# Early-fusion block on one core: norm, transposes and weight split moved from the attention phase into the last token batch

## The chip, the cores and the metric

The kernel runs on 1 core of one Trainium2 chip. The metric is device time in microseconds (us); lower is better. Engines: PE is TensorE (PEld its weight load), DVE is VectorE, ACT is ScalarE, POOL is GpSimd, SP is SyncE, which issues the transfers.

## What is computed

Three stages on 8 batches of 512 tokens, to which 32 text rows are added (544 rows of 192 values):

```
h = einsum(sin and cos of 2*pi * x * 2^band, W)      # token stage: 3456 features per token
h = concat([h, txt])                                  # 544 rows
h = h + attention(layernorm(h), w_qkv, w_o)           # 12 heads of 64
h = h + soft_moe(layernorm(h), phi, w1, b1, w2, b2)   # 4 experts, 256 slots each, hidden 768
```

All of it is float32. `layernorm` has no weights: rows minus mean, over the root of variance plus 1e-5. The expert stage makes logits of all rows against 1024 slots, one softmax over rows (dispatch) and one over slots (combine), runs each expert on its slots and adds the combined result to h.

## The kernel before

The kernel is three blocks, `tok_phase`, `attn_phase`, `ffn_phase`, called one after the other by `early_fusion_kernel`. A block ends on all engines before the next begins, and each allocates its own tiles in SBUF and PSUM. The residual rows `h` of all batches stay in SBUF, 5 tiles per batch (four of 128 rows, one of 32).

**Token phase.** A loop over 8 batches; in it 15 units (5 chunks of the input channels, three units each). VectorE makes the turns of a unit (L145 to L164: four or five instructions), ScalarE their sines (L183, L186, or L190 in the last chunk), PE multiplies with the weights (L228): 16 matmuls per full unit, 8 in the three units of the last chunk; each is two passes on PE. Features, turns and PSUM have three slots, so that ScalarE may make the features of unit u once PE is through with unit u - 3. ScalarE copies the four PSUM tiles of a batch to `h` (L199). SyncE loads weights and the first batch at the start, and then each next batch chunk by chunk as the chunks come free (L122). GpSimd does nothing. ScalarE's code already has the last batch's end outside the loop (L208, L209); PE's and VectorE's loops run over all 8 batches (L215, L136).

**Attention.** Matmuls run on float32r, which is why each operand is split in a high part (a rounding copy on ScalarE) and a low part (difference, on VectorE). Before the loop over batches:

- SyncE loads the Q/K/V weights in two halves into a staging view of `at_prob` and w_o (L485 to L487).
- GpSimd writes the identity, constants and zeroes of padding (L518 to L530); ScalarE, VectorE and PE wait for the identity and for all zeroes (`ident_ok` 6, `zero_ok` 5).
- VectorE and GpSimd do the layer norm of batch 0 (L263 sums, L268 moments, L274 and L276 inverse root on GpSimd, L282 normalised rows `hn`); PE transposes them in two groups of five (L739), ScalarE copies (L562), VectorE subtracts (L652, L655). The second group on PE waits for the first subtraction.
- ScalarE and VectorE split the weights (L617, L619, L706, L708), `w_lo`; PE waits for it.
- PE makes Q and K of heads 0 and 1 (L775, ten matmuls each), ScalarE copies (L576), VectorE subtracts (L670), and SyncE stacks the parts with ten small copies (four Q L496, four K L501, two K low L505). The first score matmul (L786) waits for them.

In the loop each engine runs through an order written out by hand (`ATTN_STAGES`). It holds the next batch's layer norm (steps LS, LM, LA) and transposes. In the last batch "the next" is batch 0 again (`(b + 1) % NB`), so at the end of attention `hn` holds the normalised rows of batch 0 after attention; nothing reads them. GpSimd adds part of the output to `h` (L544).

**Experts.** The prologue does the same once more: constants and identity on GpSimd (L1035 to L1043), layer norm of batch 0 (L1128), transposes (L1248), loads of phi, w1, b1, b2, w2 in that order on SyncE (L1012 to L1018) into staging views of `ff_logit` and `ff_comb`, splits on ScalarE (L1065 to L1069) and VectorE (L1140 to L1148). ScalarE's split of w1 waits for both w1 loads (`w1_in` 32). Then VectorE zeroes two parts of the padding of `logit` (L1150, L1151), and ScalarE enters its loop once `w_lo` is 6. PE starts the logits (L1240) when phi is split (`w_lo` 2), but has PSUM slots for four only until ScalarE takes the logits out.

## Time and profile before

| | us |
|---|---|
| median of 3 runs | 2633.57 |
| lowest to highest | 2631.47 to 2634.07 |
| the profiled execution, its own time | 2631.46 |
| its span on the core | 2629.7 |
| PE busy (93% of the span) | 2452.1 |
| DVE busy (67%) | 1772.1 |
| ACT busy (56%) | 1475.7 |
| POOL busy (9%) | 237.4 |

The times in rows are counted from the start of the span. A matmul's duration holds its latency, and matmuls overlap: the distance between two starts is what one costs in a row of many. The granted clock of PE (PEclk) is 1.00 at full speed and 0.50 at half. The idle time in brackets is that of the engine before the instruction, with what ended it.

### The profile page before, as it was taken

How to read it: one execution, taken by the hardware profiler on the slowest of the kernel's cores; microseconds unless marked ns; L12 is line 12 of the kernel's file. 1: busy time of each engine (PE TensorE's matmuls, PEld its weight loads, DVE VectorE, ACT ScalarE, POOL GpSimd, SP SyncE). 2: the span in 40 equal slices, each digit the busy share in tenths (PEclk: the TensorE clock that was granted, in tenths of full speed). 3: DMA queues.
4: the chain of work that ended last, by engine and by line, in shares of the span. 5: the costliest groups of instructions: out<-in, count | busy, mean ns of one | idle time of the engine just before them, and what ended most of it. 6: DMA issues, size and time to landing. Idle time of an engine off the chain costs nothing. (4 is left out here: it accounts for less than half of the span.)

```text
span 2629.7 us, 50583 instructions
## 1 busy us (share of the span) xinstructions
PE 2452.1 (93%) x16424; PEld 2242.0 (85%) x16424; DVE 1772.1 (67%) x3347; ACT 1475.7 (56%) x3125; POOL 237.4 (9%) x371
## 2 busy tenths in 40 slices
PE   8999999977999989898998989989689999999999
PEld 8999999976888888787887888888668987898788
DVE  8988888845767767676676767767565345535543
ACT  4444444425767767676776767767554344435442
POOL 0000000010111111111011111111110001001100
PEclk9999999987999999999999999999899999999999
DMA  3000000012212222121222212222300000000000
GB/s 120 20 20 20 16 20 20 8 54 57 60 44 57 53 56 65 45 65 44 59 50 53 61 41 64 50 59 65 128 1 7 6 0 6 6 6 0 6 6 6
DMA packets 52332, 100.43 MB, mean 38 GB/s; under 512 B 9264, under 2 KB 13872, under 8 KB 50864
## 3 DMA queue, kind: packets, MB, share of 16 engines
q1 hardware_dynamic: 52144, 98.11, 14.5%
q8 instruction: 95, 1.56, 0.3%
q14 instruction: 93, 0.76, 0.1%
HBM read 26.49 MB, written 3.34 MB: 11 GB/s over the span
## 5 line engine op out<-in xcount | busy, mean ns | idle before, releaser
L228 PE MATMUL tok_acc<-tok_w,tok_feat 128*128 128x192 f32 x3456 | 565.1, 327 | 10.1 <-ACT tok_feat L183 10.1
L228 PEld LDWEIGHTS tok_acc<-tok_w,tok_feat 128*128 128x128 f32 x3456 | 563.6, 191 | 11.3 <-issue 10.1
L677 DVE TENSOR_REDUCE at_negmax<-at_slot 128x1 f32<-128x544 f32 (+1 forms) x480 | 341.9, 712 | 137.2 <-PE at_slot L787 132.8
L684 DVE TENSOR_TENSOR at_pt_l<-at_bank,at_pt_h 128x512 fp32r<-128x512 f32 (+3 forms) x672 | 363.8, 554 | 76.9 <-ACT at_pt_h L589 67.2
L582 ACT ACTIVATE at_prob<-at_slot,at_negmax 128x544 f32<-128x544 f32 (+1 forms) x480 | 341.0, 711 | 130.3 <-DVE at_negmax L677 129.2
L589 ACT ACTIVATE at_pt_h<-at_bank 128x512 fp32r<-128x512 f32 (+3 forms) x672 | 317.4, 488 | 108.0 <-PE at_bank L808 90.4
L808 PE MATMUL at_bank<-at_ident,at_prob 128*128 128x128 f32 (+1 forms) x1920 | 294.0, 275 | 36.2 <-DVE at_pt_l L684 35.3
L786 PE MATMUL at_slot<-at_k_s,at_q_s 128*128 128x272 f32 (+1 forms) x960 | 292.4, 323 | 25.2 <-issue 16.4
L808 PEld LDWEIGHTS at_bank<-at_ident,at_prob 128*128 128x128 f32 (+1 forms) x1920 | 205.3, 131 | 75.0 <-issue 64.2
L820 PE MATMUL at_o<-at_pt_h,at_v_s 128*128 128x272 f32 x960 | 264.9, 301 | 0.0
L544 POOL TENSOR_TENSOR h<-at_scaled,h 128x192 f32 (+1 forms) x288 | 162.7, 593 | 1122.1 <-ACT at_scaled L609 1122.1
L787 PE MATMUL at_slot<-at_k_z,at_q_s 128*128 128x272 f32 (+1 forms) x960 | 260.3, 290 | 0.0
L822 PE MATMUL at_o<-at_pt_l,at_v_s 128*128 128x272 f32 x960 | 251.7, 288 | 0.0
L183 ACT ACTIVATE tok_feat<-tok_turn 128x1024 f32<-128x1024 f32 x96 | 101.5, 1058 | 232.7 <-PE tok_acc L228 209.6
L786 PEld LDWEIGHTS at_slot<-at_k_s,at_q_s 128*128 128x128 f32 (+1 forms) x960 | 167.7, 175 | 48.2 <-issue 18.4
L156 DVE SCALAR_TENSOR_TENSOR tok_turn<-tok_x,tok_freq,tok_whole 128x512 f32<-128x512 f32 x240 | 169.7, 749 | 46.0 <-ACT tok_feat L186 25.0
L820 PEld LDWEIGHTS at_o<-at_pt_h,at_v_s 128*128 128x128 f32 x960 | 180.8, 188 | 2.8 <-DVE at_pt_l L684 1.7
L822 PEld LDWEIGHTS at_o<-at_pt_l,at_v_s 128*128 128x128 f32 x960 | 181.2, 189 | 0.0
L787 PEld LDWEIGHTS at_slot<-at_k_z,at_q_s 128*128 128x128 f32 (+1 forms) x960 | 168.3, 175 | 4.2
L836 PE MATMUL at_slot<-at_wo,at_o_s 128*128 128x192 f32 x768 | 142.9, 329 | 11.0 <-ACT at_o_s L593 6.4
L1210 DVE TENSOR_TENSOR ff_y<-ff_slot,ff_b 128x192 f32<-128x192 f32 x64 | 19.9, 352 | 173.2 <-PE ff_slot L1320 173.2
L836 PEld LDWEIGHTS at_slot<-at_wo,at_o_s 128*128 128x128 f32 x768 | 122.5, 190 | 16.4 <-issue 8.0
(177 smaller groups left out, 4457.5 us busy)
## 6 DMA issues: line engine op xcount, KB each, us to landing
at_k_s<-at_qk_h SPq DMA_DIRECT2D x196, 136.0 KB, 2.4
at_q_s<-at_qk_h SPq DMA_DIRECT2D x98, 136.0 KB, 2.3
at_q_s<-at_q_l SPq DMA_DIRECT2D x98, 136.0 KB, 2.4
at_k_z<-at_k_l SPq DMA_DIRECT2D x98, 136.0 KB, 2.4
tok_x<-in_x_dram SPq DMA_DIRECT2D x40, 256.0 KB, 2.7
tok_w<-in_w_tok_dram SPq DMA_DIRECT2D x4, 1152.0 KB, 9.6
out_dram<-h SPq DMA_DIRECT2D x8, 384.0 KB, 2.7
at_prob<-in_w_qkv_dram SPq DMA_DIRECT2D x2, 1152.0 KB, 6.3
```

What stands on the lines that cost most here:

```text
L156: dve.scalar_tensor_tensor(turn[:, s, jj, :], x[:, c, :], freq[:, j:j + 1], whole[:, jj, :], ALU.mult, ALU.subtract).then_inc(turn_ok.sem, 1)
L228: last = pe.matmul(acc[t][:, 0:D], feat[:, s, kind, jj, t * P:(t + 1) * P], w[:, k, :], start=(k == 0), stop=(k == NKU - 1))
L582: act.activation(prob[0:tq, n % 2, i, :].rearrange("p (a n) -> p a n", a=2), slot_view(slot_of[step], tq, HALF), ACT.Exp, bias=negmax[0:tq ...
L589: last = act.activation(dst, src, ACT.Copy)
L677: dve.tensor_reduce(negmax[0:tq, n, i:i + 1], slot_view(slot_of[step], tq, HALF), AXXY, ALU.max, negate=True).then_inc(max_ok.sem, 1)
L684: last = dve.tensor_tensor(dst, src, high.bitcast(F32), ALU.subtract)
L786: pe.matmul(slot[0:tq, a, 0:HALF], q_s[:, par, e, q], k_s[:, par, e, k], start=True, stop=False)
L787: last = pe.matmul(slot[0:tq, a, 0:HALF], q_s[:, par, e, q], k_z[:, par, e, k], start=False, stop=True)
L808: last = pe.transpose(bank[0:kw, t * P:(t + 1) * P], prob[:, n % 2, t, (i - 1) * P:(i - 1) * P + kw], ident[:, :])
L820: pe.matmul(o_ps[:, a, 0:HALF], v_s[:, t, n, :], pt_h[:, t, q], start=(t == 0), stop=False)
L822: last = pe.matmul(o_ps[:, a, 0:HALF], v_s[:, t, n, :], pt_l[:, t, q], start=False, stop=(t == NTILE - 1))
L836: last = pe.matmul(dst, o_s[:, rows], wo[:, n, :], start=True, stop=True)
```

## The change

The identity, the `hn` rows and the layer norm's small tiles become tiles of the whole kernel (`Rows`); the split operands of attention, the two PSUM slots and the semaphores of the prologue go into `Lead`, which token phase and attention share.

- Token phase: GpSimd writes the identity and constants at the start. SyncE loads the first half of the Q/K/V weights into its own staging tile behind the token weights, the second half behind the last batch's tokens, once the first is split. PE's and ScalarE's last batch stands outside the loop. ScalarE rounds the weights (before unit 2 and before unit 8 of the last batch), GpSimd subtracts. VectorE, through with its last unit, does the layer norm of batch 0 (the inverse root on GpSimd); PE transposes the rows between unit 13 and unit 14 of the last batch; ScalarE copies and VectorE subtracts.
- Attention starts with PE's first projection. SyncE loads w_o only, and no longer waits for GpSimd's zeroes; of `k_z` GpSimd zeroes only the halves that no copy fills; the engines wait for the zeroes before the loop over batches.
- Experts: no layer norm, identity or constants for it; PE transposes at once the rows that attention left in `hn`. The zeroing of `logit`'s padding goes from VectorE to GpSimd, with that of `comb`, behind the weight split.

```diff
+class Rows:
+        self.ident = sb("ident", [P, P])
+        self.hn = sb("hn", [P, NTILE, 2 * P])
...
+class Lead:
+        self.x0h, self.x0l, self.x1s = (sb(n, [P, N], F32R) for n in ("at_x0h", "at_x0l", "at_x1s"))
+        self.w0h, self.w0l, self.w1h, self.w1l = (
+            sb(n, [P, W3], F32R) for n in ("at_w0h", "at_w0l", "at_w1h", "at_w1l"))
+        self.slots = [ctx.enter_context(nc.psum_tensor(f"at_slot{i}", [P, 2, 512], F32)) for i in range(2)]
...
@@ tok_phase, sync @@
+            sp.dma_start(stage[:, :], w0_d).then_inc(lead.w_in[0], 16)
             with sp.Fori(0, NB - 1) as b:
...
+            sp.wait_ge(lead.w_lo, 1)
+            sp.dma_start(stage[:, :], w1_d).then_inc(lead.w_in[1], 16)
@@ tok_phase, gpsimd (new) @@
+            pool.wait_ge(lead.w_hi, 1)
+            pool.tensor_tensor(lead.w0l[:, :], stage[:, :], lead.w0h[:, :].bitcast(F32),
+                               ALU.subtract).then_inc(lead.w_lo, 1)
+            pool.wait_ge(lead.w_hi, 2)
+            pool.tensor_tensor(lead.w1l[:, :], stage[:, :], lead.w1h[:, :].bitcast(F32),
+                               ALU.subtract).then_inc(lead.w_lo, 1)
+            ln.scale(pool, -1)
@@ tok_phase, vector, behind the loop @@
+            acc_out.wait(dve, 0, 4)
+            ln.whole(dve, -1, 0)
+            lead.tr_h.wait(dve, -1, 1)
+            dve.tensor_tensor(lead.x0l[:, :], lead.flat(0)[:, 0:N], lead.x0h[:, :].bitcast(F32),
+                              ALU.subtract).then_inc(lead.tr_l.sem, 1)
...
@@ tok_phase, scalar @@
-            units(NB - 1, range(2, NU))
+            act.wait_ge(lead.w_in[0], 16)
+            act.activation(lead.w0h[:, :], stage[:, :], ACT.Copy).then_inc(lead.w_hi, 1)
+            units(NB - 1, range(2, 8))
+            act.wait_ge(lead.w_in[1], 16)
+            act.activation(lead.w1h[:, :], stage[:, :], ACT.Copy).then_inc(lead.w_hi, 1)
+            units(NB - 1, range(8, NU))
+            for m in range(2):
+                act.wait_ge(lead.pro_full, m + 1)
+                act.activation((lead.x1s if m else lead.x0h)[:, :], lead.flat(m)[:, 0:N],
+                               ACT.Copy).then_inc(lead.tr_h.sem, 1)
             copy_out(NB - 1)
@@ tok_phase, tensor @@
+            def lead_rows():
+                ln.hn_ok.wait(pe, -1, NTILE)
+                for m in range(2):
+                    for t in range(NTILE):
+                        last = pe.transpose(lead.flat(m)[:, t * P:(t + 1) * P], rows.hn[:, t, m * P:(m + 1) * P],
+                                            rows.ident[:, :])
+                    last.then_inc(lead.pro_full, 1)
...
                     last.then_inc(feat_used.sem, 1)
+                    if final and u == NU - 2:
+                        lead_rows()
+            with pe.Fori(0, NB - 1) as b:
+                batch(b)
+            batch(NB - 1, True)
@@ attn_phase, tensor @@
-            run(PRO[:2], -1)
-            pe.wait_ge(w_lo, 2)
+            pe.wait_ge(lead.w_lo, 2)
             run(PRO[2:], -1)
-            pe.wait_ge(w_in[2], 16)
+            pe.wait_ge(zero_ok, 7)
+            pe.wait_ge(wo_in, 16)
@@ attn_phase, gpsimd @@
-            pool.memset(k_z[:, :, :, :].bitcast(F32), 0.0).then_inc(zero_ok, 1)
+            pool.memset(k_z[HD:P, :, 0, :].bitcast(F32), 0.0).then_inc(zero_ok, 1)
+            pool.wait_ge(zero_ok, 1)
+            pool.memset(k_z[0:HD, :, 1, :].bitcast(F32), 0.0).then_inc(zero_ok, 1)
...
@@ ffn_phase, gpsimd @@
-            ln.scale(pool, -1)
+            pool.wait_ge(w1_in, 32)
+            pool.wait_ge(w_lo, 4)
+            pool.memset(logit[:, NTILE - 1, :], 0.0).then_inc(w_lo, 1)
+            pool.memset(comb[:, NTILE - 1, :], 0.0).then_inc(w_lo, 1)
@@ ffn_phase, vector @@
-            ln.start(dve, True)
+            ln.start(dve, False)
...
-            ln.whole(dve, -1, 0)
...
-            dve.wait_ge(w_lo, 4)
-            dve.memset(logit[NT:2 * NT, NTILE - 1, :], 0.0).then_inc(w_lo, 1)
-            dve.memset(logit[2 * NT:P, NTILE - 1, :], 0.0).then_inc(w_lo, 1)
```

## Rows read from the trace of the kernel before

**Rows 1.** The page's costliest group, then windows (busy time of each engine, PEclk, DMA)

```profile
L228 PE MATMUL tok_acc<-tok_w,tok_feat 128*128 128x192 f32 x3456 | 565.1, 327 | 10.1 <-ACT tok_feat L183 10.1
...
575.24:577.80 2.56, 0.00 (x0) 0.00 (x0) 0.00 (x0) 0.36 (x2) 1.69 (x7) 1.00 0.28 58
577.90:599.88 21.98, 2.61 (x11) 1.87 (x11) 10.85 (x24) 5.27 (x4) 4.86 (x7) 0.50 0.37 155
612.77:618.84 6.07, 6.07 (x22) 6.07 (x23) 1.38 (x3) 1.68 (x4) 0.00 (x0) 0.50 0.00 0
```

**Rows 2.** Timeline of the first seam (start, us, engine, line, operation, [idle before])

```profile
574.30 1.30 ACT L199 ACTIVATE h<-tok_acc 128x192 f32<-128x192 f32 x4 [5.58 <-PE tok_acc L228]
575.99 0.34 SPq L485 DMA_DIRECT2D at_prob<-in_w_qkv_dram  x1
581.42 1.39 DVE L263 BATCH_NORM_STATS2 at_stats<-h 128x6 f32<-128x192 f32 x5 [24.74 <-POOL at_o_s L530]
587.84 1.30 PE L739 MATMUL at_slot<-at_ident,at_hn 128*128 128x128 f32 x5 [12.60 <-DVE at_hn L282]
597.27 2.55 DVE L708 TENSOR_TENSOR at_w1l<-at_prob,at_w1h 128x2304 fp32r<-128x2304 f32 x1
599.88 0.59 PE L775 MATMUL at_slot<-at_x0h,at_w0h 128*128 128x272 f32 x1 [7.79 <-DVE at_w1l L708]
602.55 0.62 ACT L576 ACTIVATE at_qk_h<-at_slot 128x544 fp32r<-128x544 f32 x1 [5.77 <-PE at_slot L775]
603.98 0.59 PE L775 MATMUL at_slot<-at_x0h,at_w0h 128*128 128x272 f32 x1 [1.47 <-DVE at_q_l L670]
607.30 2.38 SPq L501 DMA_DIRECT2D at_k_s<-at_qk_h  x4
612.77 0.59 PE L786 MATMUL at_slot<-at_k_s,at_q_s 128*128 128x272 f32 x1 [6.16 <-DMA at_k_z<-at_k_l]
```

**Rows 3.** Warm PE: line L739 (ns min/median/max), a later projection's first and last matmul

```profile
L739 PEld LDWEIGHTS at_slot<-at_ident,at_hn x90: 139/141/231, 587.8 to 1853.8; 128*128 128x128 f32 x90
...
850.16 0.40 PE L775 MATMUL at_slot<-at_x0h,at_w0h 128*128 128x272 f32 x1 [0.28 <-ACT at_prob L582]
...
851.40 0.29 PE L775 MATMUL at_slot<-at_x1s,at_w1l 128*128 128x272 f32 x1
```

**Rows 4.** Timeline: last token batch's unit 8 and end; ScalarE's weight copy

```profile
536.27 1.06 ACT L183 ACTIVATE tok_feat<-tok_turn 128x1024 f32<-128x1024 f32 x1 [3.10 <-PE tok_acc L228]
...
555.45 1.22 DVE L164 SCALAR_TENSOR_TENSOR tok_turn<-tok_turn 64x1024 f32<-64x1024 f32 x1
...
592.64 2.12 ACT L617 ACTIVATE at_w0h<-at_prob 128x2304 fp32r<-128x2304 f32 x1
```

**Rows 5.** GpSimd: groups by form, timeline beside VectorE, VectorE's L965 (ns min/median/max)

```profile
L544 POOL TENSOR_TENSOR h<-at_scaled,h 128x192 f32 x192 | 110.1, 595 | 1122.1 <-ACT at_scaled L609 1122.1
...
1933.50 3.26 POOL L965 TENSOR_SCALAR ff_disp<-ff_disp,ff_rd 128x544 f32<-128x544 f32 x2 [8.50 <-DVE ff_rd L959]
...
1935.14 1.00 DVE L965 TENSOR_SCALAR ff_disp<-ff_disp,ff_rd 128x544 f32<-128x544 f32 x1
...
L965 DVE TENSOR_SCALAR ff_disp<-ff_disp,ff_rd x40: 502/504/996, 1923.1 to 2561.1; 128x544 f32<-128x544 f32 x40
```

**Rows 6.** Second seam: timeline, the second w1 load's landing (KB, us), GpSimd's zeroing by form

```profile
1885.86 0.43 SPq L1015 DMA_DIRECT2D ff_comb<-in_w1b_dram  x1
...
1892.74 2.37 PE L1248 MATMUL ff_slot<-ff_ident,ff_hn 128*128 128x128 f32 x10 [10.81 <-DVE ff_hn L282]
...
1897.56 2.75 ACT L1068 ACTIVATE ff_w0h<-ff_logit 128x3072 fp32r<-128x3072 f32 x1
...
1911.19 0.91 DVE L1151 MEMSET ff_logit<- 64x1024 f32 x1 [0.27 <-issue]
...
ff_comb<-in_w1b_dram SPq DMA_DIRECT2D x1, 1536.0 KB, 11.2
...
L1041 POOL MEMSET ff_comb<- 128x1024 f32 x1 | 1.0, 955 | 0.0
```

More of the change, by code:

```diff
@@ L62, in wait, with __init__, sb, flat @@
         eng.wait_ge(self.sem, it * self.per + (self.per + k))
-def tok_phase(nc, sem, h, aps):
-    x_d, w_d, f_d, txt_d = aps
+class Rows:
+    def __init__(self, nc, ctx, sem, h):
+        def sb(name, shape, dt=F32):
+            return ctx.enter_context(nc.sbuf_tensor(name, shape, dt))
+        self.ident = sb("ident", [P, P])
+        with nc.sbuf_tensor("ff_hn_l", [P, NTILE, 2 * P], F32R) as turns:
+            self.hn_l = turns
+        self.hn = sb("hn", [P, NTILE, 2 * P])
+        self.stats = sb("ln_stats", [P, NTILE, 6])
+        self.mv = sb("ln_mv", [P, NTILE, 2])
+        self.rstd = sb("ln_rstd", [P, 3, NTILE])
+        self.ident_ok = sem("ident_ok")
+class Lead:
+    def __init__(self, nc, ctx, sem, h, rows):
+        def sb(name, shape, dt=F32):
+            return ctx.enter_context(nc.sbuf_tensor(name, shape, dt))
+        self.rows = rows
+        self.x0h, self.x0l, self.x1s = (sb(n, [P, N], F32R) for n in ("at_x0h", "at_x0l", "at_x1s"))
+        self.w0h, self.w0l, self.w1h, self.w1l = (
+            sb(n, [P, W3], F32R) for n in ("at_w0h", "at_w0l", "at_w1h", "at_w1l"))
+        self.slots = [ctx.enter_context(nc.psum_tensor(f"at_slot{i}", [P, 2, 512], F32)) for i in range(2)]
+        self.w_in = [sem(f"at_w_in{i}") for i in range(2)]
+        self.w_hi, self.w_lo = sem("at_w_hi"), sem("at_w_lo")
+        self.ln = LayerNorm(sem, "at_ln", h, rows.hn, rows.stats, rows.mv, rows.rstd)
+        self.tr_h, self.tr_l = Tally(sem("at_tr_h"), 2), Tally(sem("at_tr_l"), 2)
+        self.taken = sem("at_taken")
+        self.pro_full = sem("at_pro_full")
+    def flat(self, m):
+        return self.slots[m][:, :, :].rearrange("p a n -> p (a n)")
+def tok_phase(nc, sem, h, lead, aps):
+    x_d, w_d, f_d, txt_d, w0_d, w1_d = aps
+    rows, ln = lead.rows, lead.ln
     NU = CH * 3
@@ L168, in _ @@
                         dve.sem_inc(x_used.sem, 1)
+            dve.wait_ge(rows.ident_ok, 5)
+            dve.wait_ge(txt_in, 16)
+            acc_out.wait(dve, 0, 4)
[3 more added lines that the diff above has]
+                              ALU.subtract).then_inc(lead.tr_l.sem, 1)
+            lead.tr_h.wait(dve, -1, 2)
+            dve.tensor_tensor(lead.x1s[D1:P, :], lead.flat(1)[D1:P, 0:N], lead.x1s[D1:P, :].bitcast(F32),
+                              ALU.subtract).then_inc(lead.tr_l.sem, 1)
         @block.scalar
@@ L214, in _, with batch @@
             acc_ok.start(pe)
-            with pe.Fori(0, NB) as b:
+            def lead_rows():
[5 more added lines that the diff above has]
+                    last.then_inc(lead.pro_full, 1)
+            def batch(b, final=False):
                 k = 0
@@ L372, in ps @@
             return ctx.enter_context(nc.psum_tensor(name, shape, F32))
[L373 to L380 removed]
+        ident, hn = lead.rows.ident, lead.rows.hn
+        x0h, x0l, x1s = lead.x0h, lead.x0l, lead.x1s
+        w0h, w0l, w1h, w1l = lead.w0h, lead.w0l, lead.w1h, lead.w1l
         wo = sb("at_wo", [P, NH, D])
@@ L422, in attn_phase @@
             sem("at_pool_added"), 3 * NH)
-        taken = sem("at_taken")
-        pro_full = sem("at_pro_full")
+        taken, pro_full = lead.taken, lead.pro_full
         block = ctx.enter_context(nc.Block())
@@ L550, in _ @@
                 s.start(act)
-            tr_h.start(act, 2)
             proj_h.start(act, 2)
-            act.wait_ge(ident_ok, 6)
-            act.wait_ge(zero_ok, 5)
             def run(order, b):
@@ L1126, in _ @@
             tr_l.start(dve, 2)
-            dve.wait_ge(const_ok, 8)
-            ln.whole(dve, -1, 0)
+            dve.wait_ge(const_ok, 2)
             def low(b, u):
@@ L1341, in early_fusion_kernel @@
         h = ctx.enter_context(nc.sbuf_tensor("h", [P, NB * NTILE, D], F32))
-        tok_phase(nc, sem, h, (x_d, wtok_d, f_d, txt_d))
-        attn_phase(nc, sem, h, (w0_d, w1_d, wo_d))
-        ffn_phase(nc, sem, h, (phi0_d, phi1_d, w1a_d, w1b_d, b1_d, w2_d, b2_d, out_d))
+        rows = Rows(nc, ctx, sem, h)
+        with ExitStack() as early:
+            lead = Lead(nc, early, sem, h, rows)
+            tok_phase(nc, sem, h, lead, (x_d, wtok_d, f_d, txt_d, w0_d, w1_d))
+            attn_phase(nc, sem, h, lead, wo_d)
+        ffn_phase(nc, sem, h, rows, (phi0_d, phi1_d, w1a_d, w1b_d, b1_d, w2_d, b2_d, out_d))
 def laid_out(x, txt, freq, w_tok, w_qkv, w_o, phi, w1, b1, w2, b2):
```

93 lines of the change are left out of this document (25 added, 68 removed).

## The prediction, made before the changed kernel was run

> **What bounds the kernel now.** I read the page's groups first: TensorE (PE) works at the token product for 565.1 us [rows 1] of the 575.24 until its end, and the kernel's other stages are paced by it too, so a change counts where PE stands still. The longest such places are the two seams between phases, which the change rewrites, so I read both as timelines, then the windows for PE's granted clock.
>
> First seam, token phase to attention. PE's last token matmul ends at 587.84 − 12.60 = 575.24 us; the first score matmul starts at 612.77 [rows 2]. In these 37.5 us PE does ten transposes and two Q/K projections. The order is a chain: GpSimd's constants and zeroes, the layer norm on VectorE (from 581.42), transposes (587.84), their splits, the weight split (until 597.27 + 2.55 = 599.8), projections at 599.88 and 603.98, the SyncE copies that stack K, the scores [rows 2]. PE is at half clock (granted 0.50, which is 1.2 GHz) from before 577.90 until behind the first scores, and until 577.80, while it had already been idle for 2.56 us, at full clock (2.4 GHz) [rows 1].
>
> Second seam, attention to experts: layer norm again before the transposes at 1892.74; then the expert weights are split and VectorE zeroes a padding until 1911.19 + 0.91 = 1912.1, for which all of ScalarE's further work waits [rows 6].
>
> **The change, part by part.**
>
> *Constants, layer norm, transposes and their splits, weight split: out of the first seam.* From the block's start (SyncE issues at 575.99) to the first projection at 599.88 lay 23.9 us [rows 2]. What is left is the entry into the block. I take 0.4 us from the last token copy to the first projection: that copy ends at 574.30 + 1.30 = 575.60, and SyncE's first issue stood 0.39 behind it [rows 2]. PE's own entry with nothing to wait for is not in the trace; bounds 0.2 and 1.4 us.
>
> *What goes under the token phase instead.* On PE, ten transposes ahead of the last unit's matmuls: warm, one weight load every 0.14 us [rows 3], so 1.4 us, all on the path, since PE is full there. PE ends at 576.65, and the last copy, 0.36 behind it as before, at 577.0.
>
> On ScalarE, two weight copies of 2.12 us (as in the old seam [rows 4]) and two of the transposes, each under a third of that. ScalarE sits idle 3.10 us before each unit's features [rows 4] and works a unit ahead of PE, so these cost nothing. The second copy stands before unit 8, whose features start at 536.27 [rows 4], in that very gap. Without the gap it would cost 2.1 us at most. The splits' copies after unit 14 run beside PE's last 2.6 us.
>
> On VectorE the norm's chain took 587.84 − 581.42 = 6.4 us with GpSimd's two small steps. VectorE is through with the last unit at 555.45 + 1.22 = 556.67 [rows 4]. A batch is 565.1 / 8 = 70.6 us on PE (432 passes) [rows 1], so the last one starts at 504.6, and a full unit of 32 passes is 5.2 us. PE asks for the rows before the last unit, of 16 passes: 2.6 us before 575.24, at 572.6. Norm done at 563.1: 9.5 us in hand.
>
> On GpSimd two subtractions of 128x2304. It has none of that size. Its 128x192 addition takes 0.595 us [rows 5]; twelve times the columns gives 7.1 us, the upper bound if nothing interferes; VectorE's own 2.55 us [rows 2] is the lower. I take 7.1, from GpSimd's own row. Where both engines work, VectorE's scaling took 1.00 us against a median 0.504, while GpSimd was at 3.26 us for two [rows 5]. Doubled, GpSimd needs 14.2 each. First subtraction from about 507.4 (batch start 504.6, some 0.7 of the last token copies, weight copy) to 522 at worst. Second from 535.5 to 550 at worst, before the norm asks GpSimd at 557. Nothing late.
>
> By the Trainium skill ("GPSIMD Engine Reference", Key points) GpSimd shares its SBUF interfaces with VectorE and contends with instructions in a two-port mode or with two SBUF inputs. That speaks against this change, as the token work's VectorE instructions are of just these kinds, and the row above agrees. Even VectorE standing still through the whole second subtraction, 7.1 us, eats no more than the 9.5 in hand, so by the rule the sum stays, and only the late-norm rival gains weight.
>
> On SyncE's queue: the first weight load now stands behind the token loads and the text, before the second batch's token loads, which are wanted only after some 70 us; cost nothing. The second waits for GpSimd behind the last token load; nothing else queues behind it but the end. The 1152 KB of w_o are still issued first in attention, now alone; the stack copies stand behind them in the queue. The 1536 KB load landed 11.2 us after issue with 2.5 MB ahead of it [rows 6]; alone, at that pace of some 4 MB in 11 us, w_o takes 3 to 5 us and is through by 583.
>
> *The first projections at full clock.* Cold, the first ran from 599.88, ScalarE's copy started at 602.55: 2.67 us. Warm, ten matmuls go from 850.16 to 851.40 + 0.29 = 851.69, 1.53 us [rows 3], so 1.6 to the copy. PE has been idle only 0.8 us, and at the old seam the clock still stood after 2.56 us [rows 1]. Then:
> 577.4 first projection; 579.0 copy; +1.43 (602.55 to 603.98) 580.4 second projection; 582.0 its copy; 582.7 K ready to stack. SyncE is then still issuing the four Q copies (from 580.5; four K issues took 2.38 us [rows 2], so Q's end near 583.0). K issues start at 583.0. From there to the first score took 612.77 − 607.30 = 5.47 us [rows 2]: first score 588.5.
> GpSimd's zeroes in attention, some 4,960 columns at 0.955 us per 1024 [rows 6], take 4.6 us; from 577.4 they are over by 583, under the stacking. If that cover went, they would cost at most their own length.
>
> Gain at the first seam: 612.77 − 588.5 = 24.3 us. Bounds: both projections cold adds 1.1 and, partly under SyncE, 0.8; entry +1.0; so 21.4. Early entry gives 24.5. Behind the first score PE ran cold for 6.07 us [rows 1]. I leave it alike. It could be shorter (all warm: 3.0 us gained) or 3 us longer (1.5 lost).
>
> *Second seam.* The norm goes, and the transposes move from 1892.74 to about 1885. This looks like 8 us, but ScalarE's expert weight copies also wait for the load: issued at 1885.86, landing 11.2 us later, 1897.06; the copy started at 1897.56 [rows 6]. So 0.4 us is left there. The logits start earlier and wait longer. The two memsets on VectorE (0.91 each, the second at 1911.19, with gaps of 0.27) become two on GpSimd (0.955 for 128x1024, nearly the same instruction [rows 6]), back to back: 2.1 against 2.5 us, gain 0.4. Together 0.8; bounds −0.5 (GpSimd waking late) and +2.
>
> **Sum:** 24.3 + 0.8 = 25.1 us. The profiled execution took 2631.46, so 2606.4; it is 2.1 us under the median of the runs shown, 2633.57, which gives 2608.5. I forecast 2608.
>
> **The rivals.**
> *A. Rows late.* GpSimd and VectorE delay each other by more than the 9.5 us, and PE stands before the last unit. For it: the doubled row. Against it: the slack, worked out above. A delay of 12 to 16 us costs 3 to 6: 2611 to 2614. 7%.
> *B. Slower than before: ScalarE held at the second weight load.* It waits, in order, for a load that waits for GpSimd's first subtraction; behind it are unit 8's features. PE wants them at 504.6 + 8 × 5.2 = 546.2. Before that lie 1.06 of features, 2.12 of copy [rows 4] and the load, taken as long as the slow larger one of [rows 6], 11.2. So GpSimd must be done by 531.8, 24 us after its start: it decides from 10.6 ns a column, over three times the row's 3.1. To eat all 25 us it would need 49.5 us (21.5 ns a column), and 57 us makes 2641. Only a much slower path for the rounded output type could do that; no row shows one. 2%.
> *C. The second seam pays in full.* If the weight loads weren't the limit, some 7 us more: 2601. The landing row speaks against it; the issue time does not move. 3%.
> *D. The overlap doesn't do what it says: the norm stays behind the last token matmul,* because unrolling the last batch costs PE a stop, or some wait binds the norm to its end. Only the weight split (a copy of 2.12 and two subtractions of 2.55, 7 us), the constants (575.99 to 581.42, 5.4 us) and perhaps the warm clock (1.9) would be won: 12.4 to 14.3 us off the median, 2619 to 2621. The loop's turns show no stop on PE as they are. 5%.
>
> **How the numbers follow.** Forecast 83%. Its own range: gains 21.4 to 28, 2603.5 (28 off the lower, profiled time) to 2612. Adding A: 2603.5 to 2613. C and D stay outside, with part of the forecast's scatter. A measurement can tell about 0.2%, 5.3 us, from no change: all but B and a fraction of D's extremes are faster. Faster 0.97, same 0.01, slower 0.02.
>
> **What would show it.** Right: PE's tokens end 1.4 us later, ten transposes before the last unit with no wait; first score 11 to 13 us behind the last token matmul; the first projection 1.6 us from its start to its copy (2.7 if cold); no 12.6 us wait on the normalised rows; GpSimd's subtractions 7 to 14 us; in the second seam PE's transposes right at the block's start, ScalarE's weight copy at the landing of the load, and logits resumed less than 1.5 us earlier. Wrong: PE idle in the last token batch, the stacking copies landing behind w_o, or PE waiting on GpSimd's zeroes.

## The result, and the profile after

The changed kernel takes 2603.6 us (median of 4 runs, 2602.8 to 2604.3) against 2633.8 (4 runs, 2631.5 to 2635.0): a ratio of 0.988, 95% interval 0.987 to 0.990, some 30 us less. The forecast was 2608.0, range 2603.5 to 2613.0: the direction was right, but the gain is about a fifth larger than the 25.1 us of the sum. The median stands at the range's lower edge, and the ratio, applied to the 2633.57 us that the forecast started from, gives 2603.0, just below it. The profiled execution took 2603.36 us.

The token product is unchanged (565.0 us), then three windows answer to [rows 1]: TensorE's stop before the first projection, the two projections, and the stretch behind the first score. Columns: window, length, then PE, PEld, DVE, ACT, POOL busy, PEclk, DMA share, GB/s.

```profile
L321 PE MATMUL tok_acc<-tok_w,tok_feat 128*128 128x192 f32 x3456 | 565.0, 327 | 9.9 <-ACT tok_feat L258 9.9
```

```profile
575.90:577.32 1.42, 0.00 (x0) 0.03 (x1) 0.00 (x0) 0.36 (x2) 0.79 (x1) 1.00 0.00 0
577.32:583.00 5.68, 3.99 (x20) 3.46 (x20) 0.72 (x1) 0.80 (x2) 3.78 (x7) 0.78 0.85 267
588.97:594.20 5.23, 5.23 (x19) 5.23 (x20) 0.72 (x1) 1.52 (x4) 0.00 (x0) 0.51 0.00 0
```

The first seam, as a timeline of the changed kernel:

```profile
566.10 2.64 DVE L382 TENSOR_SCALAR hn<-h,ln_mv,ln_rstd 128x192 f32<-128x192 f32 x10 [1.79 <-POOL ln_rstd L376]
...
571.88 1.18 PEld L304 LDWEIGHTS at_slot<-ident,hn 128*128 128x128 f32 x10
...
574.96 1.30 ACT L274 ACTIVATE h<-tok_acc 128x192 f32<-128x192 f32 x4 [1.00 <-PE tok_acc L321]
...
576.65 0.34 SPq L573 DMA_DIRECT2D at_wo<-in_w_o_dram  x1
...
577.32 0.37 PE L830 MATMUL at_slot<-at_x0h,at_w0h 128*128 128x272 f32 x1 [1.42 <-PEq L115]
...
578.85 0.62 ACT L652 ACTIVATE at_qk_h<-at_slot 128x544 fp32r<-128x544 f32 x1 [2.58 <-PE at_slot L830]
...
580.28 0.46 PE L830 MATMUL at_slot<-at_x0h,at_w0h 128*128 128x272 f32 x1 [1.47 <-DVE at_q_l L736]
...
583.47 2.38 SPq L587 DMA_DIRECT2D at_k_s<-at_qk_h  x4
```

The wait of 12.60 us for the normalised rows and that of 7.79 for the weight split [rows 2] are gone. The transposes stand between token matmuls without a wait; the rows were ready at 566.10 + 2.64 = 568.74, 3.1 us before TensorE asked. What remains is 1.42 us of entry (TensorE's idle time), a first projection at full clock (1.53 us to its copy), a second at half clock (the granted clock fell at 580.5 us), and the stacking copies. The first score starts at 588.97 instead of 612.77: 23.8 us earlier.

GpSimd's two subtractions in the last token batch, with VectorE beside them:

```profile
506.62 6.34 DVE L220 SCALAR_TENSOR_TENSOR tok_turn<-tok_x,tok_freq,tok_whole 128x512 f32<-128x512 f32 x2
506.98 5.43 POOL L182 TENSOR_TENSOR at_w0l<-at_stage,at_w0h 128x2304 fp32r<-128x2304 f32 x1 [505.17 <-ACT at_w0h L284]
...
533.14 1.41 DVE L220 SCALAR_TENSOR_TENSOR tok_turn<-tok_x,tok_freq,tok_whole 128x512 f32<-128x512 f32 x2
...
534.84 6.00 POOL L185 TENSOR_TENSOR at_w1l<-at_stage,at_w1h 128x2304 fp32r<-128x2304 f32 x1 [22.43 <-ACT at_w1h L287]
535.73 5.79 DVE L209 TENSOR_SCALAR tok_shifted<-tok_x,tok_freq 128x512 f32<-128x512 f32 x2
```

VectorE's pair on L220 takes 1.41 us alone and 6.34 beside the subtraction, until 0.55 us behind its end: it got next to nothing done until GpSimd was through. The same holds for the pair on L209, which takes 0.88 us alone and 5.79 here.

The second seam, from the block's start:

```profile
1856.18 0.33 SPq L1062 DMA_DIRECT2D ff_logit<-in_phi_dram  x1
...
1856.58 1.94 PE L1288 MATMUL ff_slot<-ident,hn 128*128 128x128 f32 x10 [2.98 <-DVEq L59]
...
1857.51 0.43 SPq L1065 DMA_DIRECT2D ff_comb<-in_w1b_dram  x1
...
1869.47 2.77 ACT L1113 ACTIVATE ff_w0h<-ff_logit 128x3072 fp32r<-128x3072 f32 x1 [5.43 <-DMA ff_comb<-in_w1b_dram]
```

The transposes come right away, and the weight copy waits for its load all the same: 13.3 us behind the block's start, and 11.96 behind the load's issue, against 11.70 before [rows 6].

So the first seam gives 23.8 and the second next to nothing, yet the total fell by 28.1 us between the two profiled executions. The rest lies between them, in attention, whose loop the change does not touch: from the first score to the experts' block it takes 1271.8 us before and 1267.2 after. The experts' block itself, to the end of the span, takes 745.1 us before and 745.4 after. So 23.8 + 4.6 - 0.3 make the 28.1.

### The profile page after: what moved, and what is told of

The parts are those of the page before. It is cut to its first block and busy times, and to the rows that moved or that the text cites. A ratio compares the mean times of both kernels' runs of the same rounds, so it can differ in the third digit from the quotient of the medians.

```text
span 2601.6 us, 50522 instructions
## 1 busy us (share of the span) xinstructions
PE 2445.8 (94%) x16424; PEld 2237.1 (86%) x16424; DVE 1770.9 (68%) x3323; ACT 1475.6 (57%) x3125; POOL 247.6 (10%) x368
## 5 line engine op out<-in xcount | busy, mean ns | idle before, releaser
L321 PE MATMUL tok_acc<-tok_w,tok_feat 128*128 128x192 f32 x3456 | 565.0, 327 | 9.9 <-ACT tok_feat L258 9.9
L863 PE MATMUL at_bank<-ident,at_prob 128*128 128x128 f32 (+1 forms) x1920 | 294.0, 275 | 36.1 <-DVE at_pt_l L750 35.3
L841 PE MATMUL at_slot<-at_k_s,at_q_s 128*128 128x272 f32 (+1 forms) x960 | 291.4, 322 | 23.3 <-issue 16.3
L863 PEld LDWEIGHTS at_bank<-ident,at_prob 128*128 128x128 f32 (+1 forms) x1920 | 205.4, 132 | 74.8 <-issue 64.2
L220 DVE SCALAR_TENSOR_TENSOR tok_turn<-tok_x,tok_freq,tok_whole 128x512 f32<-128x512 f32 x240 | 174.6, 769 | 42.2 <-ACT tok_feat L261 20.8
L1156 ACT ACTIVATE ff_hid<-ff_slot,ff_b 128x256 f32<-128x256 f32 x192 | 73.5, 481 | 111.8 <-PE ff_slot L1280 111.8
```

What stands on the lines that cost most here:

```text
L220: dve.scalar_tensor_tensor(turn[:, s, jj, :], x[:, c, :], freq[:, j:j + 1], whole[:, jj, :], ALU.mult, ALU.subtract).then_inc(turn_ok.sem, 1)
L321: last = pe.matmul(acc[t][:, 0:D], feat[:, s, kind, jj, t * P:(t + 1) * P], w[:, k, :], start=(k == 0), stop=(k == NKU - 1))
L841: pe.matmul(slot[0:tq, a, 0:HALF], q_s[:, par, e, q], k_s[:, par, e, k], start=True, stop=False)
L863: last = pe.transpose(bank[0:kw, t * P:(t + 1) * P], prob[:, n % 2, t, (i - 1) * P:(i - 1) * P + kw], ident[:, :])
```

## The experiments

Fourteen kernels were compared with the kernel before, each on the same chip as its comparison. Its median was about 2636 us beside the first eight of them, 2637.6 beside the next four and 2635.0 beside the last two; a ratio below is to it, with its 95% interval.

**Both kernels again.** No edit.

> The kernel before, once more, for a second trace of it. In its first trace PE ran three 3.4 us stretches at half clock inside attention (1.5 us of delay each) and waited three times, 0.5 to 0.7 us each, for the K copies at the third head of a batch; the changed kernel's trace has two such stretches and none of the waits. Theory 1 (these are scatter of a single execution, not something that the change did): this trace shows another number of them, and its attention loop is up to 3 us longer or shorter. Theory 2 (the change removed them): again three stretches and two or three waits. Time: within 0.2% of before.

> The changed kernel, once more. Theory 1 (scatter): ratio to before 0.988 to 0.990, and the trace again has the first score at 589, but a different number of half-clock stretches (1 to 4) and perhaps a wait for K copies. Theory 2 (systematic): again two stretches and no wait for K copies.

The kernel before took 2636.2 (ratio 1.000, 0.999 to 1.001), the changed one 2602.9 (0.9875, 0.986 to 0.989). The first seam (from the last token matmul's start to the first score) repeats, 37.86 and 12.85 us. Attention does not: 1276.3 us before, 1267.9 after, so there the gap has grown to 8.4 us. Short stretches at half clock come in another number (five instead of three before, three instead of two after), as theory 1 said. The waits for K copies came back before, in six batches instead of three, and stayed away after the change, as theory 2 said of the changed kernel.

**Only the first seam.** The experts' block gets its own constants, layer norm and VectorE zeroing back; the rest stays changed.

```diff
             ln.rstd_ok.start(pool)
+            pool.memset(ident[:, :], 0.0).then_inc(const_ok, 1)
...
-            ln.start(dve, False)
+            ln.start(dve, True)
...
+            ln.whole(dve, -1, 0)
```

> The changed kernel with the experts' prologue put back (constants and layer norm on GpSimd and VectorE, memsets on VectorE). By my sum the second seam is worth 0.8 us, by the changed kernel's trace about nothing (from the block's start to the resumed logits 30.06 us before, 29.95 after). So: within 1 us of the changed kernel. The rival that the second seam gave the gain I had not counted: 4 to 5 us slower than the changed kernel. The rival C of the prediction, that it paid in full: 7 us slower.

2604.0 us (0.9878, 0.986 to 0.990), about 1 us more than the changed kernel, which is inside the scatter. In its trace the experts' block takes 747.0 us instead of 745.4, but ScalarE's weight copy still waits for the second load there, and starts 13.7 us behind its issue. So no gain of the second seam is shown. Rival C, that it pays in full (7 us), falls.

**A semaphore for each half of the expert weights.** ScalarE's first weight copy, and VectorE's subtraction behind it, no longer wait for the second load.

```diff
-            sp.dma_start(stage_w1, w1b_d).then_inc(w1_in, 16)
+            sp.dma_start(stage_w1, w1b_d).then_inc(w1b_in, 16)
...
-            act.wait_ge(w1_in, 32)
+            act.wait_ge(w1_in, 16)
...
+            act.wait_ge(w1b_in, 16)
```

> The changed kernel, but the experts' first weight half is split as soon as it has landed, instead of when both halves have. If the loads bound the second seam, ScalarE's copy of it moves from 13.3 us behind the block's start to about 9 (landing of the first half), VectorE's two subtractions no longer stand one behind the other at the end, and the logits resume about 6 us earlier: 5 to 6.5 us faster than the changed kernel. If something else bounds it (GpSimd's zeroing, the table load), less than 1 us.

2597.6 us (0.9855, 0.984 to 0.987), 5.3 less. ScalarE's rows of this run show the two loads as two waits; the first copy starts 9.6 us behind the block's start (1856.04 here) instead of 13.3:

```profile
1865.62 2.76 ACT L1114 ACTIVATE ff_w0h<-ff_logit 128x3072 fp32r<-128x3072 f32 x1 [1.70 <-DMA ff_logit<-in_w1a_dram]
1869.37 2.77 ACT L1116 ACTIVATE ff_w1s<-ff_comb 128x3072 fp32r<-128x3072 f32 x1 [0.98 <-DMA ff_comb<-in_w1b_dram]
```

The prediction's reason for the second seam holds: the load, not the norm, sets it.

**Transposes behind the last unit instead of ahead of it.**

```diff
-                    if final and u == NU - 2:
+                    if final and u == NU - 1:
```

> The changed kernel with PE's ten transposes behind the last token unit instead of before it. In the changed kernel the copies and subtractions of the rows (572.8 to 574.9) lie under PE's last 2.8 us. Without that cover they follow PE's end, and ScalarE's copy of the tokens stands behind them: 2.5 to 3.5 us slower than the changed kernel, PE still at full clock for the first projection. If the cover were worth nothing: no difference.

2605.2 us (0.9883, 0.987 to 0.990), 2.3 more: from the last token matmul's start to the first score 15.95 us, with TensorE entering after a wait of 2.74 us instead of 1.42. Placing ten transposes under the last unit is worth 2 us of the whole.

**Each GpSimd subtraction three times.** Same values, GpSimd busy three times as long.

```diff
+                               ALU.subtract).then_inc(lead.again, 1)
+            pool.wait_ge(lead.again, 1)
+            pool.tensor_tensor(lead.w0l[:, :], stage[:, :], lead.w0h[:, :].bitcast(F32),
...
```

> The changed kernel with each of GpSimd's two weight subtractions done three times over (same result). In the changed kernel's trace VectorE stood still through both (two instructions of 1.41 us took 6.34, two of 0.88 took 5.79), and the norm was done about 3.1 us before PE asked for it. If VectorE stands still through the whole of the second split, now some 17 us, the norm comes 11 to 12 us later and PE waits 7 to 9 us before the last unit: 7 to 9 us slower. If GpSimd only slows VectorE when it has just begun, or the slack is larger than the trace shows: less than 3 us slower.

2621.8 us (0.9944, 0.993 to 0.996): 19 us more, where 7 to 9 were the most expected. The timeline of this run, second weight:

```profile
541.16 6.08 POOL L192 TENSOR_TENSOR at_w1l<-at_stage,at_w1h 128x2304 fp32r<-128x2304 f32 x1 [16.12 <-ACT at_w1h L300]
542.12 10.73 DVE L222 TENSOR_SCALAR tok_shifted<-tok_x,tok_freq 128x512 f32<-128x512 f32 x2
547.32 5.25 POOL L195 TENSOR_TENSOR at_w1l<-at_stage,at_w1h 128x2304 fp32r<-128x2304 f32 x1
552.64 5.10 POOL L198 TENSOR_TENSOR at_w1l<-at_stage,at_w1h 128x2304 fp32r<-128x2304 f32 x1
552.89 5.41 DVE L225 TENSOR_SCALAR tok_whole<-tok_shifted 128x1024 f32<-128x1024 f32 x1
```

In 16 us VectorE finished one pair that takes 0.88 us and began an instruction that takes 0.69. TensorE's waits between 500 and 612 us of this run:

```profile
PE tok_acc L334 <- ACT tok_feat L271: 8.8, 1, 8.8
...
PE at_slot L317 <- DVE hn L395: 5.0, 1, 5.0
```

The two waits are 13.8 of the 18 us by which the last token matmul comes later. Behind them the clock stood at half, from 554.9 to 565.1 and from 589.0 to 592.4 us, which fits the rest. So rival A's mechanism is real, and dearer than I expected: I had priced the late rows alone, but the token features run out first, then the rows come late, and the clock falls besides. The changed kernel escapes it because its subtractions are short.

**TensorE kept busy through the entry of attention**, with 8 filler matmuls between the projections and 36 behind, to hold the clock.

```diff
+            def fill(count):
+                for _ in range(count):
+                    pe.matmul(o_ps[:, 0, 0:HALF], w0h[:, 0:P], x0h[:, 0:HALF], start=True, stop=True)
...
-            run(PRO[2:], -1)
+            run(PRO[2:3], -1)
+            fill(8)
+            run(PRO[3:], -1)
+            fill(36)
```

> The changed kernel with 8 matmuls of no use behind the first projection and 36 behind the second, into a bank that the next product overwrites, so that PE does not stand still while the others work. It measures what half clock costs in the first seam. By the trace PE was at half clock from 580.5 to 594.1: the second projection took 2.5 us instead of 1.4, and the 5.1 us behind the first score ran at half speed. If that is on the path: 2.5 to 3.5 us faster than the changed kernel, first score about 0.5 earlier. If ScalarE and VectorE set the pace there: under 1 us. If the fill runs past the arrival of the K copies, it is slower by what it runs past.

2604.0 us (0.9875, 0.986 to 0.989): no gain. The second projection had the full clock and the first score came 11.75 us after the block's first issue, against 12.32 in the first trace of the changed kernel. But the second trace of that kernel, without any filler, has 11.77: there the clock fell only at 585.2 us, behind both projections, and in the first at 580.5. So half clock in the second projection costs about half a microsecond, in some executions and not in others, and the filler adds nothing; the K copies still had to land.

**Two batches in a turn of attention's loop**, on TensorE, ScalarE and VectorE.

```diff
-            with pe.Fori(0, NB) as b:
-                run(steps, b)
+            with pe.Fori(0, NB // 2) as half:
+                for j in range(2):
+                    run(steps, half * 2 + j)
```

> The changed kernel, with attention's loop on PE, ScalarE and VectorE taking two batches per turn (4 turns instead of 8). PE stands still for 2.1 to 2.6 us at each of the 7 turns, with nothing in the profile that it waits for, and the half-clock stretches inside attention lie right behind such stops. Theory: the stop is the jump back itself. Then 4 of the 7 stops go: 8 to 12 us faster than the changed kernel, and half-clock stretches only behind the 3 stops left. Rival: the stop is a wait of the batch's start (copies, additions to h) which the profile does not name: no change.

2592.8 us (0.9834, 0.982 to 0.985), 10.1 less. TensorE's waits in attention, first of the changed kernel, then of this one (what is waited for, us in total, times, longest):

```profile
PE at_slot L841 <- issue: 16.3, 7, 2.6
```

```profile
PE at_slot L843 <- issue: 6.7, 3, 2.4
...
PE at_slot L843 <- DMA at_k_z<-at_k_l: 2.0, 4, 0.7
```

Each turn of the loop stops TensorE for 2.1 to 2.6 us, before and after the change alike. With three turns instead of seven 9.6 us of it are gone. But waits for K copies appeared, in the odd batches, and these gave the clue to attention's gap.

**The code moved, first try.** A DMA queue that the page calls "instruction" moves packets of 16 KB, 95 of them before. The page has two such queues:

```profile
q8 instruction: 95, 1.56, 0.3%
q14 instruction: 93, 0.76, 0.1%
```

The first is taken for TensorE's: in the written-out last token batch of the changed kernel its packets come 252 to 256 matmuls and weight loads apart, and they move when TensorE's code is moved. I set their times beside the batches. Before, in six of the eight batches a packet goes out 20.7 to 23.3 us after the batch's first score, where the K copies of its third head land; after, packets go out at 8.6 to 11.4 and at 27.9 to 30.2 us. Semaphore increments that nobody waits for move TensorE's later code without doing work.

```diff
+            for _ in range(165):
+                pe.sem_inc(pad, 1)
             with pe.Fori(0, NB) as b:
```

(130 of them in the changed kernel.)

> The kernel before with 165 semaphore increments that nobody waits for, issued by TensorE ahead of its token loop, where it stands anyway until the first features come. They do no work; they move all of TensorE's later code by 165 instructions. In the kernel before, a 16 KB packet of the instruction queue goes out 21.8 to 23.3 us after the start of an attention batch, where the K copies of that batch's third head are landing, and in three batches of the page's execution (six of a second one) TensorE waits 0.5 to 0.9 us for those copies; in the changed kernel the packet goes out at 8.3 to 10.8 and 27.9 to 29.7 us and no batch waits. Theory A, that the place of these packets costs the kernel before some of its time in attention: the packets move to about 9 and 28 us, the waits for the K copies at the third head are gone in all eight batches (2 to 3.4 us), fewer short half-clock stretches follow the turns of the loop (0 to 4 us), attention takes 1267 to 1270 us instead of 1271.8 to 1276.3, and the time is 2630 to 2633 against 2636, 3 to 6 us less, with the first seam at its 37.9 us. Theory B, that attention got shorter through something else in the change: the time is within 1 us of the kernel before and the waits stay. Theory C, that where the packets fall is chance from run to run: they come at other places than about 9 and 28 us.

> The changed kernel with 130 semaphore increments on TensorE ahead of its token loop that nobody waits for: the opposite test. Theory A: the 16 KB instruction packet now goes out about 20 to 22 us after the start of each batch, on the landing of the K copies of the third head; waits of 0.3 to 0.9 us for them come back in three to six of the eight batches, attention takes 1269 to 1274 us instead of 1267 to 1268, and the time is 2 to 6 us above the 2603 of the changed kernel. Theory B: within 1 us of the changed kernel, with no wait for K copies, whatever the packets do.

Both were a failure as totals: 2645.6 us (1.0032, 1.002 to 1.004) and 2643.7 (1.0023, 1.001 to 1.003). The increments were not hidden: the first token matmul moved from 10.1 us to 26.7 and to 21.4, at some 0.15 us an increment by the difference of the two and of a third run with 75 of them. Net of this start (16.6 us), before_shifted is 8.6 us under the kernel before, more than theory A's 3 to 6: no wait for K copies in any batch, attention 1269.5 us, though the packets went out at 4.1 to 5.8 and 23.6 to 29.4 us and not at 9 and 28. after_shifted met neither theory: packets at 1.4 to 4.9 and 25.3 to 29.0 us, no wait for K copies, and attention 1297.2 us, 30 us longer. TensorE's rows at a turn of the loop in that run:

```profile
759.99 0.39 PE L844 MATMUL at_slot<-at_k_s,at_q_s 128*128 128x272 f32 x1 [2.60 <-issue]
...
760.46 0.29 PE L845 MATMUL at_slot<-at_k_z,at_q_s 128*128 128x272 f32 x1
...
763.14 0.69 PE L819 MATMUL at_o<-at_w0h,at_x0h 128*128 128x384 f32 x1 [2.39 <-issue]
```

Behind each turn there are now two stops, some 3 us apart, and the half clock there lasts 6.8 us instead of 3.4 in six turns of seven. TensorE reaches the third head of these seven batches 29.9 us later in sum than in the changed kernel; the second stops (1.9 to 2.7 us each) are 16.0 of it, and the other 14 lie around them, where the clock is at half. In all 16 traces of this case together there are 99 stops of this kind, and within 1 us of the start of each a 16 KB packet goes out. TensorE's token loop, some 900 instructions, draws packets in its first turn only and has no stop at its turns; attention's, some 2450, draws them all along and stops at every turn. Counted from the packets' times, with two instructions a matmul, a border between two blocks of 256 instructions lies about 11 behind the loop's head in this kernel; in the others it is about 50 or more behind, and the second stop is absent. The Trainium skill ("Runtime: NRT & Kernel Launch", Instruction fetch mechanics) states that instructions come in blocks of 16 KiB, 256 instructions, and that a taken branch out of the blocks held waits for a fetch: the trace agrees with both, by the size of the packets and their distance (252 to 256 matmuls and weight loads), and by a stop of 2.1 to 2.6 us a turn. That a border close behind the target makes a second stop is what this run adds; it rests on this one kernel and on the count above, and I did not test it by itself.

**The code moved, without a delay.** 50 increments ahead of the token loop and 55 at the head of attention's block, where TensorE waits 12.6 us anyway: by that count the border then lies some 140 instructions behind the loop's head, as in the changed kernel, instead of some 245.

```diff
+            for _ in range(50):
+                pe.sem_inc(pad, 1)
...
+            for _ in range(55):
+                pe.sem_inc(apad, 1)
             pe.wait_ge(ident_ok, 6)
```

> The kernel before with 105 idle semaphore increments on TensorE, this time where TensorE waits anyway: 50 ahead of the token loop (the last runs priced an increment at about 0.15 us and showed some 8 us in which TensorE waits there for the first features) and 55 at the head of attention's block, in its wait of 12.6 us for the first transposes. Neither should move the first token matmul (10.1 to 10.4 us) or the first score. Theory A, that the place of the instruction packets costs the kernel before its time in attention: packets at about 9 and 28 us after the start of a batch, no wait for K copies at the third head in any batch, attention 1267 to 1270 us, and 3 to 6 us less than the kernel before in total. Theory B, that attention got shorter through something else, such as the tiles that the change shares: the waits may go, but attention stays at 1271 us or more and the time within 1 us of the kernel before.

2626.4 us, ratio 0.9968 (0.9956 to 0.998): 8.5 us less than the kernel before, more than theory A's 3 to 6, for 105 instructions that do nothing. First token matmul (10.02 us) and first seam (37.99 us) stayed; packets at 8.0 to 10.5 and 26.4 to 30.2 us. TensorE's waits of the repeated kernel before, 760 to 1880 us, then the same view of this kernel:

```profile
PE at_bank L808 <- DVE at_pt_l L684: 31.8, 93, 1.0
PE at_slot L775 <- ACT at_prob L582: 19.8, 35, 1.1
PE at_slot L786 <- issue: 16.0, 7, 2.5
...
PE at_slot L786 <- DMA at_k_z<-at_k_l: 3.0, 4, 0.9
```

```profile
PE at_bank L814 <- DVE at_pt_l L688: 31.7, 93, 1.0
PE at_slot L781 <- ACT at_prob L586: 19.8, 35, 1.1
PE at_slot L792 <- issue: 15.5, 7, 2.3
```

The other waits agree to 0.5 us; that for K copies is gone. The same K copies of the third batch, in the repeated kernel before and then in this one (instruction packets of 952 to 956 and of 949 to 955 us, then copies, KB, median us from issue to landing):

```profile
q8 instruction: 1, 0.02, 1.6%
q14 instruction: 1, 0.01, 0.5%
...
at_k_z<-at_k_l SPq DMA_DIRECT2D x2, 136.0 KB, 3.3
```

```profile
q14 instruction: 1, 0.01, 0.3%
...
at_k_z<-at_k_l SPq DMA_DIRECT2D x2, 136.0 KB, 2.5
```

The 8 KB packets of the other instruction queue stay where they were (20.5 to 24.1 us here) and delay no copy. Attention takes 1266.5 us, with its tiles where the kernel before has them; so the tiles that the change shares are not what shortened it. Its rest is the clock: behind some turns of the loop TensorE runs at half clock (1.2 GHz) for 3.4 us, behind others at full (2.4 GHz). Two such stretches of the repeated kernel before:

```profile
1091.84:1095.24 3.40, 3.40 (x12) 3.40 (x13) 0.72 (x1) 2.09 (x3) 0.02 (x1) 0.53 0.04 10
1410.84:1414.24 3.40, 3.40 (x22) 3.37 (x23) 1.07 (x2) 2.72 (x5) 0.17 (x1) 1.00 0.04 10
```

12 matmuls against 22 in the same time. A batch with the stretch reaches its third head 1.5 us later (24.4 against 22.8 us). Three turns had it in the first trace of the kernel before, five in the second, two in before_moved, two and three in the changed kernel's. Attention less 1.5 us for each of these and less its waits for K copies (1.9 and 3.4 us before, none after) is 1265.4, 1265.4, 1263.5, 1264.2 and 1263.4 us: the two together hold all but 2 us of the gap.

**The gains together**: the split wait, the zeroing of spare rows at the block's start, two batches or four in a turn, with 75, no and 50 idle increments.

```diff
+            pool.memset(comb[:, NTILE - 1, :], 0.0).then_inc(const_ok, 1)
...
+            with pe.Fori(0, NB // 4) as quad:
+                for j in range(4):
+                    run(steps, quad * 4 + j)
```

> Three gains of earlier runs together on top of the changed kernel: the two first-layer weight loads with a semaphore each (measured 5.3 us alone), two batches in a turn of attention's loop (10.1 us alone), and the zeroing of the gates' spare rows done at the start of the experts' block instead of behind the loads (0 to 0.4 us), with 75 idle increments on TensorE that move the instruction packets off the K copies in the odd batches (0 to 2 us). If they add up: 2603 less 15.4 to 17.5 us, 2585.5 to 2587.5. If two of them lean on the same wait, above 2590.

> The same with four batches in a turn, so that the loop jumps back once instead of three times, and without the idle increments. If each turn of the loop costs 2.1 to 2.6 us, and nothing else, two turns fewer than the kernel with two batches in a turn: 4 to 5 us less than that, so 2603 less 5.3 less 10.1 less 4 to 5 us, 2582.5 to 2584, plus 0 to 3 us for K copies that meet an instruction packet. If the gain of two batches in a turn came from elsewhere than the jump, the same as the kernel with two batches in a turn and the split wait, about 2587.5.

> The kernel with four batches in a turn, the split wait and the early zeroing, with 50 idle increments ahead of the token loop. In the run without them a packet went out at 19.9 to 21.2 us in batches 1, 3, 5 and 7, and these waited 0.70, 0.15, 0.70 and 0.54 us for K copies. Theory A: packets at about 14 to 17 us there, no such wait in any batch, 1.5 to 2.5 us less: 2576 to 2577. Theory B: the same 2578 as without the increments, with the waits elsewhere.

Two in a turn: 2586.9 us (0.9809, 0.980 to 0.982). Its 75 increments were not hidden: the first token matmul came at 13.0 us instead of 10.3. Four: 2578.2 (0.9776, 0.976 to 0.979), some 5 us better than expected and 8.7 under two in a turn. Of these, 2.7 us are the increments', some 5 the two turns less, and the one turn left has no half clock, where two of the three turns of the other kernel have it, at 1.5 us each; against them stand 2.1 us of waits for K copies. The 50 moved the packets of the odd batches from about 20.5 to 9.2 to 12.5 us and emptied the wait for K copies (2.1 us by batch); attention fell from 1251.1 to 1249.7 us, though its one turn had the half clock this time. The total shows none of it: 2578.5 (0.9785, 0.977 to 0.980), where 2576 to 2577 was expected. Four in a turn beat both kernels of this case, by 2.2% and 1.0%.

Over the 16 profiled executions and their 128 batches the packets and the K copies of the third head compare as follows. In 15 batches a packet went out 0.1 to 1.4 us behind the issue of the last of these copies: it landed 3.3 to 4.0 us after its issue, and TensorE waited 0.15 to 0.86 us. In the other 113 it landed after 2.3 to 2.7 us. Two of these waited too, 0.66 and 0.67 us, both in the kernel before: their packet went out at 17.4 us, while SyncE was issuing the K copies, and one issue took 1.87 and 1.73 us instead of 0.60, so that the last copy was issued some 1.4 us late.

## Why the prediction was off

*The first seam:* forecast 24.3 us, measured 23.8 (rows), in the traces of both repeats 23.2. The entry, from the last token copy (until 576.26) to the first projection, was 1.06 us and not 0.4, inside its bounds of 0.2 and 1.4. It came out nearly even since the token phase ended earlier than forecast (575.90 against 576.65), so that the first projection started at 577.32 (forecast 577.4); the clock held through it, as forecast, and the copies were stacked as quickly (5.5 us from the K issues to the first score). The second projection was at half clock in the first trace, which was a bound, and at full clock in the repeat, which was the value taken. The half clock behind the first score, which I left alike, lasted 5.2 us, and 2.9 in the repeat, instead of 6.1. The ten transposes cost 1.07 us on the path (forecast 1.4): the last token batch went from 70.14 to 71.21 us.

*GpSimd:* 5.4 and 6.0 us, under the 7.1 taken from the 128x192 rows. But the doubled row [rows 5] misled me on what contention looks like: GpSimd did not slow down, VectorE stood still. Of the 9.5 us in hand 3.1 were left. The sentence on the Trainium skill ("GPSIMD Engine Reference", Key points) named this contention, the trace shows it (6.34 us for 1.41), and its conclusion held (the sum stays); three times the work showed how near the edge is.

*The second seam:* forecast 0.8, measured nothing that stands out of the scatter: the experts' block takes 745.1 us before and 745.4 after, and seam1_only is about 1 us slower than the changed kernel. The reason was right, and the split wait shows it: the weight copy waits for a load, and starts 11.96 us behind its issue.

*The rivals:* neither B nor D left a trace: ScalarE's second copy and the features behind it delayed no token matmul (the last batch grew by the transposes alone), and the norm ran under the token product.

*The step that failed* is the one that the sum left out. It has two terms, the two seams, and none for attention between them: some 1270 us were taken as the same before and after without a word, since nothing in the loop changed. Measured, attention became 4.6 us shorter in the first traces and 8.4 in the second. The change puts some 870 instructions more ahead of the loop on TensorE (the last token batch written out: 864 matmuls and weight loads), and that moved the 16 KB instruction packets away from the K copies. As 870 is three blocks of 256 and about 100 more, the 105 increments of before_moved bring the loop to nearly the same place in its block, and the packets went out at the same times. before_moved prices this place at 8.5 us (5.3 to 11.6). Against it, the changed kernel (0.9875 against 0.9968) gains 24.5 us by its work, give or take some 5 by the two intervals: the 25.1 of the sum lies inside. Together they make the 33 us between the two kernels run again; the first comparison gave 30.

*What stays open:* why fewer turns lose the clock when no packet meets the copies. The nine traces with one batch in a turn in which no packet meets them, after_shifted left aside, have two or three such stretches each; the two traces of the kernel before have three and five. That is too few to call it more than chance, and I did not vary it by itself. Some 2 us of before_moved's gain beyond its waits and clock stretches are not placed either.

## What to carry to other kernels

Instructions inserted ahead of a long loop move its code, and on this kernel that alone was worth 8.5 us or cost 30: when a stage that a change doesn't touch gets faster or slower, look at the instruction queue's packets and at the stops behind the loop's turns first, and compare with a kernel that carries idle instructions only. Unroll a hot loop until its turns are few (here 2.1 to 2.6 us a turn, and the clock besides). Work that is moved to GpSimd under VectorE's should be priced by what VectorE loses, here nearly the subtraction's whole duration, and a gain hidden behind a load shared by one semaphore needs the semaphore split first.

## What the runs showed of the hardware that was not expected

- A two-input GpSimd subtraction of 128x2304 (5.1 to 6.1 us) stopped the token work's fp32 instructions on VectorE until its end: pairs of 1.41 and 0.88 us took 6.34 and 5.79, and one of 0.88 beside two subtractions 10.73.
- A 16 KB instruction packet that went out 0.1 to 1.4 us behind the issue of a 136 KB copy, with others like it under way, made that copy land after 3.3 to 4.0 us instead of 2.3 to 2.7 (15 of 128 batches), and TensorE wait up to 0.86 us.
- Each turn of a TensorE loop of some 2450 instructions stops it for 2.1 to 2.6 us; a loop of some 900 turned without a stop.
- The loop whose head stands, by count, about 11 instructions ahead of a 256-instruction border stopped twice at each turn, 1.9 to 2.7 us each (one kernel).
- An idle semaphore increment ahead of the token loop costs TensorE about 0.15 us (first matmul at 26.7 us with 165 of them, 21.4 with 130, 13.0 with 75).
